# Issuing the softmax-shift transfers from GpSimd's software DMA queue in a gated cross-attention and mixture-of-experts layer

## What was changed

The helper `shifts` moves from SyncE to GpSimd, unchanged but for the engine. GpSimd issues the very first shift behind its projection loop and the others inside its batch bodies: at step k = 1 that of batch b's second half, at k = 5 that of batch b+1's first half; body 0, which did nothing before, is added. SyncE's loop keeps the loads alone, each behind the end of `pass2` of the batch whose slot it takes; the expert weights get an explicit wait for the end of `pass2` of batch 6.

```diff
@@ SyncE
-            def shifts(hf, b, half):
-                sp.wait_ge(s_n2, hf + 1)
-                for hh in range(2):
-                    sp.dma_start(QQ[SHIFT:SHIFT + 2 * NS, b % RING, NP * hh + 4 * half:NP * hh + 4 * half + 4]
-                                 .rearrange("r h t -> r (h t)"), shift[:, 64 * hh:64 * hh + 64]).then_inc(s_mr, 16)
...
             write_pieces(2)
-            shifts(0, 0, 0)
             load(2)
-            shifts(1, 0, 1)
             write_pieces(3)
...
-            shifts(2, 1, 0)
-            for b in range(1, B):
-                shifts(2 * b + 1, b, 1)
-                if b + 2 < B:
-                    sp.wait_ge(s_stt, 8 * b)
-                    load(b + 2)
-                if b + 1 < B:
-                    shifts(2 * b + 2, b + 1, 0)
+            for b in range(1, B - 2):
+                sp.wait_ge(s_stt, 8 * b)
+                load(b + 2)
+            sp.wait_ge(s_stt, 8 * (B - 1))
             for dst, src in ((w1, a["w1"].rearrange("e p f -> p e f")),
...
@@ GpSimd
+            def shifts(hf, b, half):
+                pool.wait_ge(s_n2, hf + 1)
+                for hh in range(2):
+                    pool.dma_start(QQ[SHIFT:SHIFT + 2 * NS, b % RING, NP * hh + 4 * half:NP * hh + 4 * half + 4]
+                                 .rearrange("r h t -> r (h t)"), shift[:, 64 * hh:64 * hh + 64]).then_inc(s_mr, 16)
...
-            def body(b, prev3, prev2, prev):
+            def body(b, prev3, prev2, prev, cur, p1):
                 for k in range(NP):
...
                     if prev2 and k == 1:
                         ffn_norm(b - 2)
+                    if cur and k == 1:
+                        shifts(2 * b + 1, b, 1)
+                    if p1 and k == 5:
+                        shifts(2 * b + 2, b + 1, 0)
                     if prev:
                         if k == 3:
                             y_sum(2 * b - 1, 1)
...
+            shifts(0, 0, 0)
+            body(0, False, False, False, True, True)
             pool.wait_ge(s_abias, 1)
-            body(1, False, False, True)
-            body(2, False, True, True)
-            for b in range(3, B + 1):
-                body(b, True, True, True)
-            body(B + 1, True, True, False)
-            body(B + 2, True, False, False)
+            body(1, False, False, True, True, True)
+            body(2, False, True, True, True, True)
+            for b in range(3, B - 1):
+                body(b, True, True, True, True, True)
+            body(B - 1, True, True, True, True, False)
+            body(B, True, True, True, False, False)
+            body(B + 1, True, True, False, False, False)
+            body(B + 2, True, False, False, False, False)
```

## What the kernel has to compute

```python
xn = layernorm(x)
att  = where(causal, heads(xn @ Wq) @ heads(xn @ Wk).T * scale, -inf)
y    = softmax(att) @ heads(xn @ Wv)                      # 256 x 256 per head
attc = heads(xn @ Wcq) @ heads(ctx @ Wck).T * scale
y   += softmax(attc) @ heads(ctx @ Wcv)                   # 256 x 64 per head
x    = x + tanh(g_xattn) * (y @ Wp + bp)
z      = layernorm(x)
idx    = argmax(softmax(z @ Wr + br))                     # one of 8 experts per token
h      = relu((ln(z) * ln_g + ln_b) @ W1[idx] + b1[idx])
x      = x + tanh(g_ffn) * gate * (h @ W2[idx] + b2[idx])
```

## Where the time went without the edit

| what | before |
|---|---|
| time, median of 3 runs | 319.94 us (317.12 to 322.08) |
| profiled execution: its own time / its span | 317.39 / 315.7 us |
| granted clock, mean | 0.858 |
| PE / DVE / ACT / POOL busy | 229.1 / 209.9 / 145.6 / 113.9 us |
| software queue q0: packets, MB | 1504, 3.17 |
| hardware queue q1: packets, MB | 35976, 26.34 |
| chain that ended last, by engine | PE 31%, DMA 22%, DVE 17%, SyncE's queue 17% |
| of it, DMA QQ<-shift | 12% |

### Profiler output for the unedited kernel

The page is one execution under the profiler, slowest core; times in us unless marked ns, Lnnn a source line. Parts: engine busy times, 40 slices in busy tenths (PEclk is TensorE's granted clock), DMA queues, the critical chain, the costliest instruction groups (busy, mean ns, idle before and its releaser), DMA issues.

```text
span 315.7 us, 8621 instructions
## 1 busy us (share of the span) xinstructions
PE 229.1 (73%) x3119; PEld 170.9 (54%) x3119; DVE 209.9 (67%) x676; ACT 145.6 (46%) x249; POOL 113.9 (36%) x168
## 2 busy tenths in 40 slices
PE   0894624574998896996996998998662039999990
PEld 0352314463765665664764665665332029999980
DVE  2899966794784884794885887984336605666760
ACT  1546614132563445354452553666421017778750
POOL 6489792130020310340340333225256201444442
PEclk9997986568997998798996997999955557999997
DMA  6313697978027054072081180014960621233300
GB/s 181 55 23 93 157 191 154 232 142 212 7 50 122 6 99 74 4 149 58 19 157 34 41 165 4 4 40 146 319 192 30 184 69 50 79 101 99 99 26 11
DMA packets 38098, 30.59 MB, mean 97 GB/s; under 512 B 11864, under 2 KB 34141, under 8 KB 37224
## 3 DMA queue, kind: packets, MB, share of 16 engines
q1 hardware_dynamic: 35976, 26.34, 36.4%
q0 software_dynamic: 1504, 3.17, 3.2%
q10 hardware_dynamic: 576, 0.53, 0.6%
HBM read 19.91 MB, written 10.18 MB: 95 GB/s over the span
## 4 chain that ended last, share of the span: by engine, by line
PE 31%; DMA 22%; DVE 17%; SPq 17%; issue 6%; POOL 3%; DVEq 1%; ACT 1%; POOLq 0%; ACTq 0%
DMA QQ<-shift 12%; SPq L368 7%; PE ps_all L1382 5%; PE ps_all L1207 5%; PE ps_all L1174 4%; SPq L373 4%; PE ps_all L1391 4%; PE ps_all L1230 3%; DVE top L844 3%; DMA xs_scr<-rcd,slot 2%; DMA QQ<-q_scr 2%; PE ps_all L1242 2%; DMA probs<-xs_scr 2%; SPq L381 2%; DVE w L802 2%
## 5 line engine op out<-in xcount | busy, mean ns | idle before, releaser
L844 DVE TENSOR_REDUCE top<-ps_all 128x7 f32<-128x448 f32 x128 | 73.3, 617 | 39.4 <-PE ps_all L1178 39.2
L651 ACT ACTIVATE probs<-ps_all 128x896 f32<-128x896 f32 x64 | 58.7, 917 | 58.6 <-PE ps_all L1199 57.0
L1174 PE MATMUL ps_all<-K,QQ 100*64 100x128 bf16 (+3 forms) x512 | 48.3, 297 | 11.7 <-DMA K<-ones_row 4.0
L1207 PE MATMUL ps_all<-QQ,K 100*64 100x256 bf16 (+3 forms) x512 | 37.4, 255 | 20.5 <-DMA QQ<-shift 19.9
L520 POOL TENSOR_TENSOR y_sb<-yn 128x128 f32<-128x128 f32 x16 | 7.3, 456 | 113.0 <-DVE yn L874 113.0
L1207 PEld LDWEIGHTS ps_all<-QQ,K 100*64 100x64 bf16 x512 | 22.8, 118 | 31.9 <-issue 27.7
L584 POOL DMA_INDIRECT out<-probs x23 | 22.6, 983 | 39.2 <-DVE probs L1088 37.6
L1174 PEld LDWEIGHTS ps_all<-K,QQ 100*64 100x64 bf16 x512 | 26.3, 128 | 18.4 <-issue 8.7
L1178 PE MATMUL ps_all<-causal,ident_bf 128*64 128x128 bf16 x256 | 32.5, 244 | 0.0
L1199 PE MATMUL ps_all<-ident_bf,causal 128*64 128x128 bf16 x256 | 31.4, 237 | 0.0
L1073 DVE TENSOR_TENSOR probs<-ps_all,cols 128x512 f32<-128x512 f32 x23 | 15.9, 691 | 23.2 <-PE ps_all L1382 22.7
(11 more groups left out here) (172 smaller groups left out, 437.2 us busy)
## 6 DMA issues: line engine op xcount, KB each, us to landing
QQ<-q_scr SPq DMA_DIRECT2D x8, 416.0 KB
q_scr<-w SPq DMA_DIRECT2D x16, 192.0 KB, 4.0
probs<-xs_scr SPq DMA_DIRECT2D x23, 129.0 KB, 2.2
QQ<-q_scr SPq DMA_DIRECT2D x16, 128.0 KB
w<-in_w SPq DMA_DIRECT2D x1, 2048.0 KB, 10.5
k_scr<-w SPq DMA_DIRECT2D x8, 192.0 KB, 3.7
K<-k_scr SPq DMA_DIRECT2D x8, 192.0 KB
x_sb<-in_x SPq DMA_DIRECT2D x4, 256.0 KB, 4.5
```

What stands on the lines that cost most here:

```text
L651: act.activation(probs[:, k, :].rearrange("p (a t) -> p a t", a=2)[:, :, 0:BW], pb(2 + 2 * (k % 2), 2).rearrange("p (a t) -> p a t", a=2)[ ...
L844: dve.tensor_reduce(top[:, j, 7 * i:7 * i + 7], pb(at[i])[:, 0:BW].rearrange("p (g k) -> p g k", k=64), AX_X, ALU.max).then_inc(s_red, 1)
L1174: pe.matmul(pb(bank)[rows, col:col + 64 * (u + 2)], q[:, 64 * u:64 * u + 64], k[:, 0:64 * (u + 2)], start=(col == 0), stop=False, skip_gro ...
L1207: pe.matmul(bank[rows, col:col + T - 64 * u], kk[:, TC + 64 * u:TC + 64 * u + 64], q[:, 64 * u:T], start=(col == 0), stop=False, skip_grou ...
```

## Timing with the edit

Slower: a run takes 8.1% more time than it did.

The changed kernel takes 343.49 us (median of 4 runs, 342.78 to 344.67) against 318.53 us (median of 4 runs, 316.99 to 322.08) for the kernel before: a ratio of 1.0805, 95% interval 1.0722 to 1.0888. It is slower by some 25 us. All ratios here are over fast runs alone, without those that came out over 1.5% above the fastest of their kernel, and so they differ a little from the quotients of the medians printed beside them.

A forecast was written before the change was run, and what follows sets the result against it. TensorE was taken to bound the attention stage, nearly gapless apart from seven waits for a shift, 19.9 us together. Terms of -5, +5, +10 and -2 us gave +8 us: forecast 328 us, 80% range 315 to 341 us.

The forecast's parts named there:

- The step that failed: First shift of each later batch, issued after GpSimd's normalisation: 1 to 2.7 us late in six or seven batches, about +10 us.
- the sum: Whole forecast change in time: -5 + 5 + 10 - 2 = +8 us.
- The sign of the weights: Expert weights loaded some 6 us earlier, which may clear a scatter's way near 220 us: -2 us.
- The five waits at batch starts: TensorE's waits for shifts at the starts of batches 2 to 6, 11.5 us: about 5 us expected back.
- Batch 0: First shift waits for GpSimd's last subtraction at 67.3 us; TensorE starts some 6 us later, part given back: +5 us.

## Review

### Why the prediction was wrong

The main cause of the 25 us is this: with the shifts gone from SyncE's queue, each load and the expert weights go out at the end of the batch that frees their place, ahead of the shift for `pass2` step 4, and the shift then lands only when most of the load's data are through. The same order made on SyncE's own queue, shifts unmoved, cost 14 us by its ratio of 1.0448 and 17 us by the medians (331.31 against 314.41 us). Most of the rest lies in the late start of batch 0: batch 1 starts 7.1 us later. With the changed kernel's loads cut to one of 16 heads the waits at step 4 were 0.8 us at the most in the batches that load, and the time was 313.43 us against 314.93 us for the kernel before; that run also loses the waits for loads that the kernel before had, so it shows that the load's data make the wait, and not what the order alone costs.

- Right: the change makes the kernel slower, and batch 0 starts later because GpSimd is still busy with subtractions. GpSimd was free at 68.9 us, SyncE before had issued the first shift at 61.5 us. That the shift for step 4 becomes a new wait was right too, but for another reason than the one given.
- The step that failed: the wait at step 4 was put down to GpSimd, at 1 to 2.7 us a batch and 10 us in all, from its normalisation and two issues at a scatter's price. GpSimd was 0.3 to 0.6 us late in batches 1 to 7 and an issue took 0.6 us. What was left out is where SyncE's loads go once no shift stands ahead of them: in batch 2 the load moved from 7.0 us after the batch's start to 1.0 us before it. The shift took 5.20 us to land there, 7.01 us in batch 1, and 2.05 us in batch 6, which has no load. The waits are 2.9 to 4.9 us in batches 1 to 5, 19.4 us together, and 6.25 us in batch 7: 25.7 us where the sum had 10.
- The sign of the weights was wrong. Loading them 6 us earlier was forecast to gain 2 us near the end. They met the last shift (7.07 us to land), and the stage from batch 7 to the end grew by 10.0 us. With the weights held until that shift had landed the kernel took 334.79 us against 314.41 us, 5 to 6 us less than the changed kernel's ratio, and the wait was 1.33 us instead of 6.25 us.
- The five waits at batch starts were forecast to give back 5 of 11.5 us; all were gone, for the shift of step 0 now met no load. This did not help, because the load now goes out closer ahead of a shift that TensorE asks for. In both kernels TensorE went on 13.0 to 14.2 us after a load's first issue; it asked for the shift 10.6 to 12.7 us after that issue before and 8.5 to 10.1 us after it in the changed kernel. It is not that step 4 is dearer than step 0: with each load held until the shift of step 4 had landed, TensorE asked 9.1 to 9.4 us after the load's first issue, at step 0, waited there for 20.6 us in all, and the kernel took 342.05 us against 314.41 us.
- Batch 0: forecast +5 us; batch 1 starts 7.1 us later, of which 1.6 us were there before the first shift was made. The first shift also took longer to land, 6.33 us instead of 3.23 us, beside the load of batch 2 that it had been ahead of. With the first shift given back to SyncE, batch 1 started only 1.9 us earlier: the next shift then met the load of batch 2 and was waited for 5.56 us.
- Not in the sum at all: the clock. Over batches 1 to 5 TensorE was busy 97.0 us against 91.9 us with the same multiplications, at a mean granted clock of 0.85 against 0.90. Behind each of the five stalls (2.9 to 4.9 us) the granted clock fell to 0.50, for 34 us together against 20 us before. Half of the 10.4 us lost there is slower work.

Open stays what the software queue costs by itself. Where no load was in flight a shift on it landed in 2.05 to 2.1 us, and before, SyncE's shift of step 4 in batch 2, whose second transfer went out at 110.56 us, had landed by 112.69 us, when TensorE used it: 2.1 us at the most, so no difference is seen there. A run with the old order on the new queue was tried, but SyncE's load went out 0.4 us ahead of the shift, and the time was 333.03 us against 314.93 us.

### What to carry to other kernels

When a small transfer that is waited for shares a queue with large ones, ask which of the large ones it was ahead of, not only which it was behind: moving it to another queue also sets those free to go earlier. Look up how long after the bulk transfer's first issue the small one is asked for, and hold it against the time that the bulk takes (here 8.5 to 10.1 us against some 13 us); let the bulk go out where that distance is largest. A transfer on a queue of its own is not ahead of what is already queued: 2.05 us to land alone, 4.4 to 7.0 us behind a load here.

### What the runs showed of the hardware

A second queue did not let 64 small packets pass a load. In batch 1 of the changed kernel they moved among the load's packets over some 4.7 us; in batch 6, with nothing beside them, in about 0.8 us. The transfers view of the two stretches, 98.5 to 103.5 us and 215.5 to 218 us (queue: packets, MB, share of 16 engines):

```profile
DMA packets 175, 0.46 MB, mean 92 GB/s; under 512 B 113, under 2 KB 113, under 8 KB 121
...
q1 hardware_dynamic: 110, 0.43, 48.7%
q0 software_dynamic: 64, 0.02, 3.7%
```

```profile
q0 software_dynamic: 64, 0.02, 6.7%
```

The Trainium skill, "DMA: Bandwidth & Descriptors", section on queues, rings and completion order, says that each DMA engine takes turns between its queues, a packet at a time. A packet is there a group of descriptors, and these rows don't show where such a group ends. The packets of the two queues do lie among each other here, and the shift takes 7.01 us from issue to landing all the same: its last packet ended at 103.47 us, the load's last at 103.45 us. Some 50 of the load's 110 packets in the stretch hold 8 KB each, the others under 512 B.

In these runs a load held a shift up as far as it was queued ahead of it. In a run where the shift of batch 2 went out 0.4 us behind a load's first issue, with most of the load still to be issued, it landed in 4.76 us, 5.8 us after that first issue and not 13 us after it.

How much a few stalls cost in clock was not expected either: with the loads cut to one of 16 heads, which took the stalls away, batches 1 to 5 ran at a granted clock of 1.00 and TensorE was busy 83.8 us, against 97.0 us at 0.85 for as many multiplications. The length of a stall alone doesn't tell how it goes on: before, the first multiplications behind a wait of 2.49 us took 0.59 us, those behind 3.08 us 0.38 us, and the granted clock fell behind both.
